# Attention bodies of a two-layer decoder in another order, with the last unit of each attention split in two

## The chip, the cores and the metric

The kernel runs on one Trainium2 chip, on all eight of its cores. Each core takes four of the 32 sequences and works alone: there is no exchange between cores. The metric is the device time of one execution in microseconds (us), set by the slowest core. TensorE (PE) multiplies matrices and turns tiles, VectorE (DVE) and ScalarE (ACT) read the products, GpSimd (POOL) does small work on the side, and SyncE (SP) issues transfers.

## The reference, cut to what matters

Six sublayers, each followed by a residual sum and a norm. The letters A to F name them in the kernel.

```python
x = _layernorm(x + _L0_attn_ref(x, ...))            # A: linear attention, phi = elu + 1
x = _layernorm(x + _L0_xattn_ref(x, ctx, ctx, ...)) # B: softmax attention over the context, causal mask
x = _layernorm(x + _L0_ffn_ref(x, ...))             # C: 2 shared and 4 routed relu experts, top 2 of a softmax gate
x = _layernorm(x + _L1_attn_ref(x, ...))            # D: self attention with rotary embedding, causal mask
x = _layernorm(x + _L1_xattn_ref(ctx, x, mask, ...))# E: attention over the context, relative bias, key mask
x = _layernorm(x + _L1_ffn_ref(x, ...))             # F: one gelu expert, weighted by a softmax router
```

B, D and E each compute `softmax(q k^T + mask) v Wo` with 16 heads of 8 features, over sequences of 64 tokens.

## The kernel before

A core holds 256 tokens as two tiles `t` of 128 (two sequences each), and the 16 heads of an attention as two halves of eight. A **unit** is a tile and a half, (t, half), four to an attention. A unit passes these steps, each a function of an engine's program:

- PE `scores` (L400) multiplies queries by masked keys into the PSUM bank `ps_s[t][half]`; half 0 uses rows 0 to 63 of the array and half 1 rows 64 to 127. A `mask` (L359) or a `seed` (L680, L947) has written the mask or the bias there before.
- DVE `maximum` (L942) and `shift` (L954) take the row maximum of each head and subtract it.
- ACT `exponentiate` (L715); PE `turn_probs` (L420) transposes four pairs of heads into `ps_t[half]`; ACT or DVE copies them to `probsT` (`take_probsT`, L721 and L962); PE `attend` (L432) multiplies them by the values, which carry a column of ones, so that each product holds the denominators too.

When both halves of a tile are attended, DVE `divide_heads` (L880) divides, PE `turn_heads` (L443) turns, ACT `take_headsT` (L726) copies, and PE `project_out` (L447) adds the output projection to what `open_out` (L451) has put into `y_sum[t]` (the residual and a bias). DVE `collect` and `variance` take the statistics of the norm, ACT `deviation` (a logarithm and an exponential; POOL's power for some norms) gives the inverse deviation, DVE `normalize` (L915) writes `x_new`, PE `turn_x` (L355) turns it and ACT `take_xT` (L695) copies it for the next sublayer.

Each engine runs its own list in the order in which it is written, and waits for counters (semaphores) of the others; the order is set by hand, in one `attention_body` for each engine (PE L458, ACT L746, DVE L967), called for B, D and E. D is followed by E in the same body: `following` is E there, and its queries (`project`, `take_q`) and scores stand inside D's body. B is followed by the experts of C, E by those of F (`first_tile`, L557, does four hidden blocks of tile 0 early). `keep_busy` (L297) multiplies a tile that nobody reads, 512 columns at a time, to fill PE's pauses.

At the end `feed_forward_F` (DVE, L1077) computes the router's softmax with POOL's power (`exponentiate_gate`, L1160, `g_exp`), weights the expert's output, and normalizes both tiles; `out` leaves in one transfer for each tile.

Of the kernel before, what the change touches and what calls it, by code (L numbers as in the profile page):

```python
# [9 lines left out]
ALU = mybir.AluOpType  # L10
# [9 lines left out]
P = 128  # L20
# [14 lines left out]
BY_LOG = (1, 2, 3)  # L35
NEG = -(2.0**100)
# [65 lines left out]
def build(nc, x, xT_in, ctxT_in, pack_a, pack_b, pack_c, rows, w_experts, b2_rows, rel_table, key_mask, out):  # L102
    with ExitStack() as ctx:
# [73 lines left out]
        ps_s = [[bank(f"ps_s{t}{i}") for i in range(HALVES)] for t in range(T)]  # L177
# [7 lines left out]
        def names(*which):  # L185
# [13 lines left out]
        s_context_mm, s_kT, s_vBE = names("context_mm", "kT", "vBE")  # L199
# [5 lines left out]
            "proj", "q", "scores", "max", "shifted", "exp", "turned")  # L205
        s_probsT = [sem(f"s_probsT_half{half}") for half in range(HALVES)]
        s_av, s_headsT_mm, s_headsT, s_y = names("av", "headsT_mm", "headsT", "y")
        s_eps, s_log = names("eps", "log_var")
# [87 lines left out]
        def _(pe):  # L296
# [134 lines left out]

            def attend(lay, t, half):  # L432
                pe.wait_ge(s_probsT[half], lay.tile(t))
                if lay is not LAYER_D:
                    pe.wait_ge(s_vBE, (lay is LAYER_E) + 1)
                for i in range(half * PAIRS, (half + 1) * PAIRS):
                    for b in range(BT):
                        mm = pe.matmul(ps_m[t][batch(b), i * 2 * HV:(i + 1) * 2 * HV], probsT[:, t, i, batch(b)],  # L438
                                       v_heads[lay.name][:, t * BT + b, i, :], start=True, stop=True)
# [18 lines left out]
            def attention_body(lay, following=None):  # L458
# [11 lines left out]
                turn_heads(lay, 0)  # L470
                open_out(lay, 0)
                turn_probs(lay, 1, 1)
# [3 lines left out]
                keep_busy(ps_t[0], 2)  # L476
                if following:
                    turn_x(n, 0)
                    turn_heads(lay, 1)
                else:  # L480
                    turn_heads(lay, 1)
                    turn_x(n, 0)
                open_out(lay, 1)
                keep_busy(ps_t[0], 1)
                if following:
                    project(following, 0)
                    project_out(lay, 1)
                    scores(following, 0, 0)
                    scores(following, 0, 1)
                    keep_busy(ps_t[0], 2)  # L490
                    turn_x(n, 1)
                    project(following, 1)
                    for half in range(HALVES):
                        scores(following, 1, half)
                else:
                    if lay is LAYER_E:
                        gate(1, 0)
                    project_out(lay, 1)
# [96 lines left out]
            keep_busy(ps_s[0][0], 2)  # L595
            pe.wait_ge(s_const, 1)
            turn_x(0, 0)
            masks(LAYER_B, 0)
# [3 lines left out]
            scores(LAYER_B, 0, 0)  # L602
            project(LAYER_B, 1)
            scores(LAYER_B, 0, 1)

            pe.wait_ge(s_vBE, 1)
            mask(LAYER_B, 1, 0)
            scores(LAYER_B, 1, 0)
            pe.wait_ge(s_vBE, 2)
            pe.wait_ge(s_kT, 2)  # L610
            mask(LAYER_B, 1, 1)
            scores(LAYER_B, 1, 1)
# [27 lines left out]
        def _(act):  # L640
# [30 lines left out]
            def take_values_B():  # L671
                act.wait_ge(s_zeros, 3)
                take_values("B", ps_s[1][0], 0, BC, s_vBE)

            def take_context_E():
                act.wait_ge(s_context_mm, 2)
                take_values("E", ps_s[1][1], 0, BC, s_vBE)
                act.copy(kT["E"][:], ps_s[1][1][:, N:2 * N]).then_inc(s_kT, 1)

            def seed(t, half):  # L680

                act.wait_ge(s_rel_keys, t + 1)
                act.wait_ge(s_shifted, LAYER_D.unit(t, half))
# [3 lines left out]
            def deviation(n, t):  # L687
# [4 lines left out]
                act.wait_ge(s_log, (n - BY_LOG[0]) * T + t + 1)  # L692
                act.activation(rstd[:, t, :], log_var[:, t, :], ACT.Exp, scale=-0.5).then_inc(s_rstd, 1)
# [21 lines left out]
            def exponentiate(lay, t, half):  # L715
# [3 lines left out]
                               scale=HD**-0.5 if lay is not LAYER_E else 1.0).then_inc(s_exp, 1)  # L719

# [25 lines left out]
            def attention_body(lay, following=None):  # L746
                exponentiate(lay, 0, 0)
                if following:
                    seed(0, 0)
# [4 lines left out]
                exponentiate(lay, 1, 1)  # L754
                take_headsT(lay, 0)
                take_probsT(lay, 1, 1)
# [5 lines left out]
                else:  # L762
                    deviation(lay.norm + 1, 0)
                if following:
                    take_xT(lay.norm + 1, 0)
                take_headsT(lay, 1)
# [567 lines left out]
```

## Time and profile before

| | us |
|---|---|
| Time, median of 3 runs | 97.58 (97.43 to 97.63) |
| The profiled execution | 97.58 |
| its span on the slowest core, core 1 | 95.4 |
| spans of all cores | 94.1 to 95.4 |
| TensorE busy on core 1 | 83.9 |
| VectorE, ScalarE, GpSimd busy | 50.3, 47.6, 23.2 |

The span runs from the first to the last instruction of a core; 2.2 us of the profiled execution lie around it. Times in the rows are counted from the span's start on core 1. Roughly, A ends at 13 us, B takes 13 to 29, C 29 to 52, D 52 to 70, E 70 to 83 and F the rest. TensorE is busy for 88% of the span, yet in B, D, E and F it often is one link of a chain over several engines, so a share alone doesn't say what a step is worth.

### The profile page before, as it was taken

The page shows a single profiled execution, that of the slowest core. Times are in us where ns is not written, and L with a number is a line of the kernel's source. Part 1 is how long each engine was busy: PE and PEld are TensorE (multiplying, and loading weights), DVE is VectorE, ACT ScalarE, POOL GpSimd, SP SyncE. Part 2 cuts the span into 40 slices and gives each one's busy share as a digit, 9 for nine tenths or more (in the row PEclk, how much of TensorE's full clock was granted, in tenths as well). Part 3 has the DMA queues.
Part 4 walks back from the last instruction along what each step waited for, and adds up shares of the span by engine and source line. Part 5 has one row for each costly group of instructions (what it writes and reads, how often), then busy time and mean ns, then how long its engine had stood idle before and what let it go on. Part 6 is the DMA issues. An engine that isn't in the chain of part 4 may idle for free.

```text
span 95.4 us, 1874 instructions; the slowest of 8 cores (94.1 to 95.4 us)
## 1 busy us (share of the span) xinstructions
PE 83.9 (88%) x698; PEld 59.7 (63%) x698; DVE 50.3 (53%) x164; ACT 47.6 (50%) x122; POOL 23.2 (24%) x31
## 2 busy tenths in 40 slices
PE   6998988999999899999999999999895999998400
PEld 2693633247768699999999783467541488586300
DVE  0207892992633039802204665996639676353671
ACT  5033075828446645545552448896562485554200
POOL 7310065000019700000000027980000000129440
PEclk9999999999999999999999999999999999999985
DMA  2899999999800000000000000000000000000001
GB/s 36 163 254 295 254 304 330 304 312 227 227 31 7 0 0 3 0 0 0 7 0 0 0 0 0 0 7 0 0 0 0 0 7 0 0 0 0 0 0 55
DMA packets 3049, 6.73 MB, mean 71 GB/s; under 512 B 353, under 2 KB 1633, under 8 KB 3042
## 3 DMA queue, kind: packets, MB, share of 16 engines
q1 hardware_dynamic: 2754, 6.44, 24.5%
q10 hardware_dynamic: 288, 0.20, 0.7%
q8 instruction: 5, 0.08, 0.3%
q14 instruction: 2, 0.02, 0.1%
HBM read 6.50 MB, written 0.13 MB: 70 GB/s over the span
## 4 chain that ended last, share of the span: by engine, by line
PE 67%; DVE 17%; POOL 5%; issue 5%; ACT 4%; POOLq 1%; ACTq 0%
PE ps_s L537 9%; PE ps_s L415 8%; PE ps_s L553 6%; PE ps_m L438 6%; PE ps_s L300 4%; PE ps_t L429 4%; PE ps_m L553 4%; POOL g_exp L1164 3%; PE ps_m L300 3%; DVE x_new L917 2%; DVE row_max L944 2%; PE ps_s L528 2%; DVE heads L886 2%; PE ps_t L553 2%; PE ps_m L372 2%
## 5 line engine op out<-in xcount | busy, mean ns | idle before, releaser
L743 ACT ACTIVATE shifted<-ps_s,pc 128x256 f32<-128x256 f32 (+1 forms) x36 | 14.5, 425 | 11.7 <-PE ps_s L537 8.0
L537 PE MATMUL ps_s<-xT,w_ff 128*128 128x256 f32 x40 | 11.9, 380 | 0.0
L944 DVE TENSOR_REDUCE row_max<-ps_s 128x8 f32<-128x512 f32 x12 | 8.2, 686 | 4.2 <-PE ps_s L415 4.2
L1147 POOL TENSOR_TENSOR rstd<-var_eps,minus_half 128x1 f32<-128x1 f32 x6 | 3.4, 568 | 25.7 <-DVE var_eps L899 25.6
L958 DVE TENSOR_TENSOR shifted<-ps_s,row_max 128x512 f32<-128x512 f32 x12 | 8.3, 691 | 0.4
L553 PE MATMUL ps_s<-w_ff,shifted 128*128 128x128 f32 x48 | 8.1, 281 | 0.1
L553 PEld LDWEIGHTS ps_s<-w_ff,shifted 128*128 128x128 f32 x48 | 7.4, 191 | 1.0 <-ACT shifted L743 0.5
L1189 POOL TENSOR_TENSOR k_heads_D<-qkT,pa 128x512 f32<-128x512 f32 x2 | 2.1, 1050 | 24.4 <-DVE qkT L939 24.4
L718 ACT ACTIVATE probs<-shifted 128x512 f32<-128x512 f32 x12 | 7.2, 629 | 1.0 <-DVE shifted L958 0.8
L429 PE MATMUL ps_t<-pa,probs 128*128 128x128 f32 x48 | 7.5, 278 | 0.2 <-ACT probs L718 0.2
L1198 POOL TENSOR_TENSOR rel_keys<-rel,key_neg 128x1024 f32<-128x1024 f32 x2 | 4.6, 2346 | 12.0 <-DMA rel<-in_rel_table 12.0
L723 ACT COPY probsT<-ps_t 128x512 f32<-128x512 f32 x9 | 5.3, 587 | 4.4 <-PE ps_t L429 4.3
L415 PE MATMUL ps_s<-k_heads_B,qT 64*64 64x512 f32 x32 | 6.7, 613 | 0.8 <-ACT qT L704 0.4
L429 PEld LDWEIGHTS ps_t<-pa,probs 128*128 128x128 f32 x48 | 5.5, 140 | 2.1 <-ACT probs L718 1.2
L300 PE MATMUL ps_s<-nothing 128*128 128x512 bf16 x14 | 5.4, 506 | 0.9 <-POOL nothing L1202 0.9
L537 PEld LDWEIGHTS ps_s<-xT,w_ff 128*128 128x128 f32 x40 | 6.1, 192 | 0.0
L528 PE MATMUL ps_s<-xT,w_ff 128*128 128x128 f32 x32 | 5.3, 287 | 0.4 <-issue 0.4
L553 PEld LDWEIGHTS ps_m<-w_ff,shifted 128*128 128x128 f32 x32 | 4.8, 191 | 0.4
L553 PE MATMUL ps_m<-w_ff,shifted 128*128 128x128 f32 x32 | 4.9, 274 | 0.0
L528 PEld LDWEIGHTS ps_s<-xT,w_ff 128*128 128x128 f32 x32 | 4.2, 191 | 1.0 <-issue 0.6
L300 PE MATMUL ps_m<-nothing 128*128 128x512 bf16 x15 | 4.7, 381 | 0.0
L553 PE MATMUL ps_t<-w_ff,shifted 128*128 128x128 f32 x32 | 4.6, 283 | 0.1
(175 smaller groups left out, 155.4 us busy)
## 6 DMA issues: line engine op xcount, KB each, us to landing
w_ff<-in_w_experts SPq DMA_DIRECT2D x7, 512.0 KB, 12.2
pc<-in_pack_c SPq DMA_DIRECT2D x1, 605.0 KB, 9.4
rel<-in_rel_table SPq DMA_DIRECT2D x2, 256.0 KB, 15.5
b<-in_b_rows SPq DMA_DIRECT2D x1, 448.0 KB, 15.8
pb<-in_pack_b SPq DMA_DIRECT2D x1, 289.5 KB, 5.0
pa<-in_pack_a SPq DMA_DIRECT2D x1, 204.5 KB, 3.8
pb<-in_pack_b SPq DMA_DIRECT2D x1, 128.5 KB, 4.2
xT<-in_xT SPq DMA_DIRECT2D x1, 128.0 KB, 2.7
```

The costliest lines, as they stand in the source:

```text
L300: pe.matmul(bank_[:], nothing[:].broadcast_to([P, P]), nothing[:].broadcast_to([P, 512]), start=True, stop=True)
L415: mm = pe.matmul(ps_s[t][half][batch(b), :], q[rows_, batch(b)], k_heads[lay.name][rows_, t * BT + b, :, :], start=False, stop=True, skip_ ...
L429: mm = pe.transpose(ps_t[half][:, i * P:(i + 1) * P], probs[:, t, first:first + 2, :], ident)
L438: mm = pe.matmul(ps_m[t][batch(b), i * 2 * HV:(i + 1) * 2 * HV], probsT[:, t, i, batch(b)], v_heads[lay.name][:, t * BT + b, i, :], start= ...
L528: pe.matmul(h_bank[j % 3][:, tok(t)], w1(expert(f, 0), j), xT[:, 1 + 3 * f, tok(t)], start=True, stop=True).then_inc(s_mm1, 1)
L537: pe.matmul(h_bank[j % 3][:, 0:N], w1(e, j % FB), xT[:, 1 + 3 * f, :], start=True, stop=True)\
L553: pe.matmul(acc_bank[group][t][:, t * D:(t + 1) * D], h[:, (f * C_BLOCKS + j) % RING, tok(t)], w2(e, j % FB), start=first and (t == 0 or g ...
L718: act.activation(probs[:, t, some, :], shifted[:, t, some, :], ACT.Exp, scale=HD**-0.5 if lay is not LAYER_E else 1.0).then_inc(s_exp, 1)
L723: act.copy(probsT[:, t, half * PAIRS:(half + 1) * PAIRS, :], ps_t[half][:])\
L743: act.activation(h[:, k % RING, some], h_bank[j % 3][:, some], ACT.Relu if f == 0 else ACT.Gelu, bias=W("C_b1" if f == 0 else "F_b1")[:, j ...
L944: dve.tensor_reduce(row_max[:, t, half * HH:(half + 1) * HH], ps_s[t][half][:].rearrange("p (h k) -> p h k", k=S), AX.X, ALU.max).then_inc ...
L958: dve.tensor_tensor(shifted[:, t, some, :], ps_s[t][half][:].rearrange("p (h k) -> p h k", k=S), row_max[:, t, some].unsqueeze(2).broadcas ...
```

## The change

Seven things are done together.

1. In B the two halves' scores of a tile stand next to each other on PE, and the masks ahead of them. The values of B's context are copied by DVE (`take_values_B`), and those of E by ACT earlier.
2. DVE's `maximum` takes both halves of a tile in one instruction of 1024 elements (two banks, declared as one tensor), and waits for the second half's scores. The two `shift` follow it.
3. The last unit (1, 1) is exponentiated in two pieces of 256 elements, turned in two (two transposes into `ps_t[1]`, two into `ps_s[1][1]`), copied by ACT and DVE, and attended behind two waits.
4. PE's body: `turn_last_probs` stands ahead of `open_out`, `project_out` of tile 1 ahead of what follows the attention, `turn_heads` of tile 1 ahead of `turn_x`, and there are fewer `keep_busy`.
5. ACT's body from D to E: the seeds stand elsewhere, and `take_q` of E's tile 1 behind the first exponential of E. One matmul on PE (`s_marked`) goes ahead of a seed.
6. DVE divides tile 1 before it normalizes tile 0 in D; E's `router_shift` of tile 0 stands ahead of the statistics of tile 1.
7. In F, DVE goes through tile 0 up to `normalize` and then through tile 1. The last inverse deviation is ACT's logarithm and exponential, behind a table load, in place of POOL's power.

```diff
 # PE
+            def turn_last_probs(lay):
+                pe.wait_ge(s_exp_early, lay.a + 1)
+                pe.wait_ge(s_probsT[1], lay.tile(0))
+                for i in range(2):
+                    mm = pe.transpose(ps_t[1][:, i * P:(i + 1) * P], probs[:, 1, HH + 2 * i:HH + 2 * i + 2, :], ident)
+                mm.then_inc(s_turned_early, 1)
+                pe.wait_ge(s_exp, lay.unit(1, 1))
+                for i in range(2):
+                    mm = pe.transpose(ps_s[1][1][:, i * P:(i + 1) * P], probs[:, 1, HH + 2 * i + 4:HH + 2 * i + 6, :],
+                                      ident)
+                mm.then_inc(s_turned, 1)
...
-                keep_busy(ps_m[0], 2)
+                if lay is not LAYER_E:
+                    keep_busy(ps_m[0], 2 if lay is LAYER_B else 3)
                 turn_probs(lay, 0, 0)
-                keep_busy(ps_m[1], 2)
+                keep_busy(ps_m[1], 1)
                 turn_probs(lay, 0, 1)
                 keep_busy(ps_m[1], 1)
                 attend(lay, 0, 0)
                 attend(lay, 0, 1)
                 turn_probs(lay, 1, 0)
                 turn_heads(lay, 0)
+                turn_last_probs(lay)
                 open_out(lay, 0)
-                turn_probs(lay, 1, 1)
                 project_out(lay, 0)
                 attend(lay, 1, 0)
                 attend(lay, 1, 1)
...
+                turn_heads(lay, 1)
                 open_out(lay, 1)
-                keep_busy(ps_t[0], 1)
+                turn_x(n, 0)
+                project_out(lay, 1)
 # ACT
+            def exponentiate_last(lay):
+                act.wait_ge(s_shifted, lay.unit(1, 1))
+                for i in range(2):
+                    some = slice(HH + 4 * i, HH + 4 * i + 4)
+                    act.activation(probs[:, 1, some, :], shifted[:, 1, some, :], ACT.Exp,
+                                   scale=HD**-0.5 if lay is not LAYER_E else 1.0)\
+                        .then_inc(s_exp if i else s_exp_early, 1)
+            def take_last_probsT(lay):
+                act.wait_ge(s_turned_early, lay.a + 1)
+                act.copy(probsT[:, 1, PAIRS:PAIRS + 2, :], ps_t[1][:, 0:2 * P]).then_inc(s_probsT_early, 1)
...
                 exponentiate(lay, 0, 0)
-                if following:
-                    seed(0, 0)
+                if lay is LAYER_E:
+                    take_q(LAYER_E, 1)
                 exponentiate(lay, 0, 1)
...
             feed_forward(1)
+            act.preload_act_table_set("natural_log_exp_and_others")
+            deviation(*LAST)
 # DVE
+            def maximum(lay, t):
+                dve.wait_ge(s_scores, lay.unit(t, 1))
+                dve.tensor_reduce(row_max[:, t, :], ps_s_tile[t][:].rearrange("p (h k) -> p h k", k=S), AX.X, ALU.max)\
+                    .then_inc(s_max, 1)
...
                 take_probsT(lay, 1, 0)
+                dve.wait_ge(s_turned, lay.unit(1, 1))
+                dve.tensor_copy(probsT[:, 1, PAIRS + 2:, :], ps_s[1][1][:, 0:2 * P].rearrange("p (i n) -> p i n", n=P))\
+                    .then_inc(s_probsT[1], 1)
                 dve.wait_ge(s_y, lay.tile(0))
...
+                divide_heads(1, lay)
+                normalize(n, 0, y_sum[0])
                 if lay is LAYER_D:
                     seed(1, 0)
+                if lay is LAYER_E:
+                    router_shift(0)
                 dve.wait_ge(s_y, lay.tile(1))
                 collect(n, 1, y_sum[1])
                 variance(n, 1)
-                if lay is LAYER_D:
-                    maximum(LAYER_E, 0, 0)
                 normalize(n, 1, y_sum[1])
```

The first place is PE's list in B, from the turn of A's output (L357) to the first fill behind the scores. Before:

```order
L357 MATMUL ps_m<-pa,x_new 128x128
L362 MATMUL ps_s<-causal,id 128x512 x2
L372 MATMUL ps_m<-xT,pb 128x128
L357 MATMUL ps_m<-pa,x_new 128x128
L415 MATMUL ps_s<-k_heads_B,qT 64x512 x2
L372 MATMUL ps_m<-xT,pb 128x128
L415 MATMUL ps_s<-k_heads_B,qT 64x512 x2
L362 MATMUL ps_s<-causal,id 128x512
L415 MATMUL ps_s<-k_heads_B,qT 64x512 x2
L362 MATMUL ps_s<-causal,id 128x512
L415 MATMUL ps_s<-k_heads_B,qT 64x512 x2
```

and of the change (L361 is `turn_x`, L366 `mask`, L376 `project`, L419 `scores`, L304 `keep_busy`):

```order
L366 MATMUL ps_s<-causal,id 128x512 x2
L304 MATMUL ps_t<-nothing 128x512
L361 MATMUL ps_m<-pa,x_new 128x128
L376 MATMUL ps_m<-xT,pb 128x128
L361 MATMUL ps_m<-pa,x_new 128x128
L419 MATMUL ps_s<-k_heads_B,qT 64x512 x4
L376 MATMUL ps_m<-xT,pb 128x128
L366 MATMUL ps_s<-causal,id 128x512 x2
L419 MATMUL ps_s<-k_heads_B,qT 64x512 x4
```

Scores that stood in four groups of two matmuls stand in two groups of four, and nothing else stands between the halves of a tile.

The second place is ACT's list where D passes into E: the end of D's body from the last logarithm on, and E's first exponentials and copies (L697 and L724 are `take_xT`, L704 and L731 `take_q`). Before:

```order
L691 ACTIVATE log_var<-mean_var,eps 128x1
L693 ACTIVATE rstd<-log_var 128x1
L697 COPY xT<-ps_m 128x128
L704 COPY qT<-ps_m 128x128
L718 ACTIVATE probs<-shifted 128x512 x2
L723 COPY probsT<-ps_t 128x512 x2
L718 ACTIVATE probs<-shifted 128x512 x2
```

and of the change:

```order
L714 ACTIVATE log_var<-mean_var,eps 128x1
L719 ACTIVATE rstd<-log_var 128x1
L724 COPY xT<-ps_m 128x128
L745 ACTIVATE probs<-shifted 128x512
L731 COPY qT<-ps_m 128x128
L745 ACTIVATE probs<-shifted 128x512
L764 COPY probsT<-ps_t 128x512 x2
L745 ACTIVATE probs<-shifted 128x512
L753 ACTIVATE probs<-shifted 128x256 x2
```

The copy of E's tile 1 queries moves behind E's first exponential.

The third place is the end of DVE's list, F's router weight of tile 1 and the last norm (L1034 and L1082 begin a `router_weight`, L1085 and L1131 apply it). Before:

```order
L1034 TENSOR_REDUCE g_sum<-g_exp 128x1
L1036 RECIPROCAL g_inv<-g_sum 128x1
L1038 TENSOR_SCALAR g_probs<-g_exp,g_inv 128x1
L1041 SCALAR_TENSOR_TENSOR y_F<-b,g_probs,x_new 128x128
L1085 SCALAR_TENSOR_TENSOR y_F<-ps_t,g_probs,y_F 128x128
L891 BN_STATS stats<-y_F 128x6
L895 BN_AGGR mean_var<-stats 128x2
L899 TENSOR_SCALAR var_eps<-mean_var 128x1
L1085 SCALAR_TENSOR_TENSOR y_F<-ps_t,g_probs,y_F 128x128
L891 BN_STATS stats<-y_F 128x6
L895 BN_AGGR mean_var<-stats 128x2
L899 TENSOR_SCALAR var_eps<-mean_var 128x1
```

and of the change:

```order
L1131 SCALAR_TENSOR_TENSOR y_F<-ps_t,g_probs,y_F 128x128
L929 BN_STATS stats<-y_F 128x6
L933 BN_AGGR mean_var<-stats 128x2
L937 TENSOR_SCALAR var_eps<-mean_var 128x1
L958 TENSOR_SCALAR x_new<-y_F,mean_var,rstd 128x128
L1082 TENSOR_REDUCE g_sum<-g_exp 128x1
L1084 RECIPROCAL g_inv<-g_sum 128x1
L1086 TENSOR_SCALAR g_probs<-g_exp,g_inv 128x1
L1089 SCALAR_TENSOR_TENSOR y_F<-b,g_probs,x_new 128x128
L1131 SCALAR_TENSOR_TENSOR y_F<-ps_t,g_probs,y_F 128x128
L929 BN_STATS stats<-y_F 128x6
L933 BN_AGGR mean_var<-stats 128x2
```

Tile 0's norm with its `normalize` (L958) now stands ahead of tile 1's router weight.

## Rows read from the trace of the kernel before

**Rows 1.** The page: its head, and the granted TensorE clock in 40 slices
```profile
span 95.4 us, 1874 instructions; the slowest of 8 cores (94.1 to 95.4 us)
...
PEclk9999999999999999999999999999999999999985
```

**Rows 2.** The chain of waits, core 1, B: start us, us, what
```profile
12.84 0.53 DVE k_heads_B L924 x2
...
15.36 1.08 PE ps_s L415 x4
...
19.51 1.01 PE ps_s L415 x4
20.52 0.54 PE ps_m L300 x2
21.06 0.44 PE ps_t L429 x4
...
23.74 0.27 DVE den_inv L884
...
26.74 0.27 DVE den_inv L884
```

**Rows 3.** VectorE in order of time, core 1, B and D
```profile
16.49 0.69 DVE L944 TENSOR_REDUCE row_max<-ps_s 128x8 f32<-128x512 f32 x1 [1.83 <-PE ps_s L415]
17.21 0.69 DVE L958 TENSOR_TENSOR shifted<-ps_s,row_max 128x512 f32<-128x512 f32 x1
...
61.82 0.68 DVE L944 TENSOR_REDUCE row_max<-ps_s 128x8 f32<-128x512 f32 x1
```

**Rows 4.** The chain of waits, core 1, D and E
```profile
61.22 0.70 DVE shifted L958
61.94 0.64 ACT probs L718
62.62 0.66 PE ps_t L429 x4
...
63.49 1.13 PE ps_m L438 x32
64.65 0.27 DVE den_inv L884
...
70.19 1.10 PE ps_s L415 x6
...
73.58 0.28 ACT qT L704
73.90 1.19 PE ps_s L415 x8
...
78.31 0.27 DVE den_inv L884
...
81.31 0.27 DVE den_inv L884
```

**Rows 5.** ScalarE in order of time, core 1, B
```profile
21.53 0.59 ACT L723 COPY probsT<-ps_t 128x512 f32<-128x512 f32 x1 [1.54 <-PE ps_t L429]
```

**Rows 6.** The chain of waits, core 1, end of E and F
```profile
83.34 0.34 PE ps_m L449 x2
...
87.67 1.65 POOL g_exp L1164
...
90.25 0.35 DVE y_F L1085
...
91.41 0.56 POOL rstd L1147
...
93.05 0.35 DVE x_new L917
```

**Rows 7.** Transfers of the experts' weights: the five late ones, and time to landing
```profile
L284 SPq DMA_DIRECT2D w_ff<-in_w_experts x5: 612/639/1049, 7.0 to 10.1; - x5
...
DMA to landing us min/median/max: 7.0/12.2/14.0
```

More of the change, by code:

```diff
@@ L35 @@
 BY_LOG = (1, 2, 3)
+LAST = (5, 1)
 NEG = -(2.0**100)
@@ L602, in _ @@
             scores(LAYER_B, 0, 0)
+            scores(LAYER_B, 0, 1)
             project(LAYER_B, 1)
-            scores(LAYER_B, 0, 1)
-            pe.wait_ge(s_vBE, 1)
+            pe.wait_ge(s_vB, 1)
             mask(LAYER_B, 1, 0)
-            scores(LAYER_B, 1, 0)
-            pe.wait_ge(s_vBE, 2)
+            pe.wait_ge(s_vE, 1)
             pe.wait_ge(s_kT, 2)
             mask(LAYER_B, 1, 1)
-            scores(LAYER_B, 1, 1)
+            for half in range(HALVES):
+                scores(LAYER_B, 1, half)
             attention_body(LAYER_B)
@@ L682, in seed @@
                 act.wait_ge(s_rel_keys, t + 1)
+                if t and half:
+                    act.wait_ge(s_marked, 1)
                 act.wait_ge(s_shifted, LAYER_D.unit(t, half))
@@ L763, in attention_body @@
                     deviation(lay.norm + 1, 0)
+                take_headsT(lay, 1)
+                take_xT(lay.norm + 1, 0)
                 if following:
-                    take_xT(lay.norm + 1, 0)
-                take_headsT(lay, 1)
-                if not following:
-                    take_xT(lay.norm + 1, 0)
-                if following:
+                    seed(1, 1)
                     take_q(following, 0)
-                    seed(1, 1)
-                if not following:
+                else:
                     act.wait_ge(s_pc, 16)
-                    for j in range(2):
+                    for j in range(3):
                         activate(lay is LAYER_E, j, t=0)
@@ L778, in attention_body @@
                 if not following:
-                    for j in range(2, HALF_BLOCKS):
-                        activate(lay is LAYER_E, j, t=0)
+                    activate(lay is LAYER_E, 3, t=0)
                 take_xT(lay.norm + 1, 1)
-                if following:
-                    take_q(following, 1)
             def take_gate():
@@ L804, in _ @@
             take_xT(0, 1)
-            take_values_B()
+            take_context_E()
             take_q(LAYER_B, 1)
-            take_context_E()
             attention_body(LAYER_B)
@@ L927, in mask_keys_B, with take_values_B @@
                     last.then_inc(s_kh["B"], 1)
+            def take_values_B():
+                dve.wait_ge(s_context_mm, 1)
+                for odd in range(2):
+                    rows_ = slice(odd * S, (odd + 1) * S)
+                    last = dve.tensor_copy(v_heads["B"][rows_, :, :, odd * HV:odd * HV + HD],
+                                           ps_s[1][0][rows_, 0:N].rearrange("p (b i m) -> p b i m", b=BC, m=HD))
+                last.then_inc(s_vB, 1)
             def rope_products(t, i):
@@ L954, in shift @@
             def shift(lay, t, half):
-                dve.wait_ge(s_max, lay.unit(t, half))
+                dve.wait_ge(s_max, lay.tile(t))
                 some = slice(half * HH, (half + 1) * HH)
@@ L968, in attention_body @@
                 for t in range(T):
+                    maximum(lay, t)
                     for half in range(HALVES):
-                        if lay is not LAYER_E or t + half:
-                            maximum(lay, t, half)
                         shift(lay, t, half)
@@ L1077, in feed_forward_F @@
             def feed_forward_F():
-                for t in range(T):
-                    router_shift(t)
+                router_shift(1)
                 for t in range(T):
                     router_weight(t)
-                for t in range(T):
                     dve.wait_ge(s_sum_F[t], 1)
@@ L1090, in feed_forward_F @@
                     variance(5, t)
-                for t in range(T):
                     normalize(5, t, y_F[:, t, :])
@@ L1218, in _ @@
             exponentiate_gate()
-            for t in range(T):
-                deviation(5, t)
+            deviation(5, 0)
 def constants():
```

81 lines of the change are left out of this document (43 added, 38 removed).

## The prediction

> **What bounds the kernel now.** I read the page first, then the chain of waits from B to the end, then each engine in order of time around the places that the change touches. The page says that TensorE is busy nearly throughout and that its granted clock is full until the last two of 40 slices [rows 1]. The chain says more: in C it is TensorE alone, and nothing there is edited. In B, D, E and F it goes round the engines, and there the order of the lists decides.
>
> In B the chain stays on TensorE from the first scores at 15.36 through the last of four such groups at 19.51 (1.01 to 1.08 each), a fill of 0.54 and the turns, to the first division at 23.74 [rows 2]. VectorE meanwhile has idled 1.83 before its first maximum at 16.49 [rows 3]. So B's bound is TensorE's order, not VectorE's work. In E one row holds all the scores of a tile: eight matmuls in 1.19, where B needs 1.08 for four [rows 2, 4]. The two halves use different rows of the array, and in E nothing stands between them: they run side by side. That is the largest thing in this trace.
>
> The sum is made against the profiled execution's 97.58, which is also the median of the three runs; 2.2 of it lie around the span and stay.
>
> **B, scores to first division.** The normalize of tile 0 stands behind one masking instruction instead of two, which take 0.53 together [rows 2]: the first scores start 0.25 earlier, at 15.11. Step by step from there:
> - The maximum starts 1.13 later, as before (15.36 to 16.49) [rows 2, 3], at 16.24, but then both halves are done.
> - The maximum of 1024 elements is nowhere in the trace. One of 512 lasts 0.69, and the step from one 512 instruction to the next independent one is 0.60 (61.22 to 61.82) [rows 3, 4]. So it costs 1.20 to 1.38; I take 1.25 to the next start, since the lower figure is a step and this one has a dependent behind it. First shift 17.49, second 0.60 later, 18.09.
> - Shift to exponential is 0.72 (61.22 to 61.94), exponential to turn 0.68 (61.94 to 62.62) [rows 4]. The first half's turn starts at 18.89, lasts 0.44 on TensorE, a fill 0.27 [rows 2], so the second half's starts at 19.60.
> - A turn to its end is 0.66 [rows 4]; the copy 0.59 and a hand-over of 0.04 [rows 5]; the second half of attend 0.59, being the 1.16 from 63.49 to 64.65 [rows 4] less half of its 1.13. First division: 19.60 + 0.66 + 0.63 + 0.59 = 21.48, against 23.74.
>
> That is **2.3** gained. VectorE's new copies of B's values (two of at most 0.69, the price of 512 elements [rows 3]) lie in its idle 1.83; without that cover they would cost up to 1.4. ScalarE's context copies move ahead of tile 1's queries, which VectorE does not need before 18.7 (17.49 + 2 x 0.60).
>
> **The last unit in halves.** From the first division to the second it is 3.00, in B (23.74 to 26.74) and E (78.31 to 81.31) alike [rows 2, 4]. In between lie the division, the turn of the heads, their copy, the projection and attend. The old turn of the last unit, 0.44 on TensorE [rows 2], stands before the projection, but the projection waits for the heads' copy anyway. So I give the halves 0.1 in B and 0.1 in E, **0.2** in all; nothing (they add an instruction on each of three engines, covered by the 0.57 that attend of the first half takes) and 0.44 each are the bounds. Behind the second division of B there is one fill less, and the third hidden block is ahead of the logarithm: **0.1**, between 0 and 0.27.
>
> **D.** Tile 1 is divided ahead of tile 0's normalize, so E's first scores come earlier than 70.19 [rows 4]. I take 0.3, because ScalarE now does a seed ahead of the heads' copy and another ahead of the queries. But E's second scores wait for `take_q`, which now stands behind E's first exponential, and that waits for both halves: 69.9 + 1.13 + 1.25 + 0.72 = 73.0, the exponential 0.64 less its overlap, 0.6, and 0.32 from query copy to scores (73.58 to 73.90) [rows 4]: 73.9, where they are now. D's gain is **0**; bounds 0 and 0.7 (if the first scores came 1.0 earlier).
>
> **E, second scores to first division.** 73.90 + 1.13 for the scores, a turn 0.44, a fill 0.27, turn, copy and half of attend (0.66 + 0.63 + 0.59): 77.62 against 78.31 [rows 2, 4, 5]. **0.7** gained, by the two fills ahead of the turns and one between them that are gone. VectorE would be free at 73.90 + 1.13 + 1.25 + 0.60 + 0.60 = 77.48, 0.14 earlier; with the maximum at 1.38 it is just as late.
>
> **F.** The projection of tile 1 (0.34 [rows 6]) now stands ahead of the router's product, in the time in which TensorE waits for a copy: **0.2** of the 0.34. The router's shift of tile 0 ahead of the statistics frees POOL's first power, but the second, at 87.67, must still wait for tile 1's shift. At the end there is a trade. Tile 0's last product and norm, 1.16 from 90.25 to 91.41, no longer lie in tile 1's way; instead tile 1's router weight now queues on VectorE behind a normalize that waits for POOL's power (0.56) and takes 0.35 [rows 6]. I take **0** between a gain of 1.1 and a loss of 0.9. The table load and the logarithm stand behind ScalarE's last activation, where it has nothing else to do until the statistics of tile 1 come. The matmul for `s_marked` takes the place of a fill.
>
> **Sum.** 2.3 + 0.2 + 0.1 + 0 + 0.7 + 0.2 + 0 = 3.5, and 97.58 - 3.5 = **94.1**. Its own range is 93.2 to 94.9: the maximum's 0.13 in B and the same in E, and about half of D's and F's bounds.
>
> **The rivals.**
> - *The clock falls once in E.* By the working above TensorE ends E's first scores at 71.0 (69.9 + 1.1), has some 1.2 of turn, projection and fills, and its next scores at 73.9: a pause of some 1.6. The granted clock is full through every pause of today's trace, and falls to 1.2 GHz only in the last slices, behind the last matmul [rows 1]; that speaks against it. If E's scores (1.19) and two turns (0.44 each) ran at the lower level, they would take twice as long [rows 2, 4]: at most 2.1, and about half of it where the fall comes late, so 95.2 to 96.2. The Trainium skill (TensorE: Matmul & The Clock Gate, What's actually happening) has the throttled state as the default that activity releases; by that rule fewer fills are a danger by themselves.
> - *B's halves do not run side by side.* Then the maximum, which waits for both, comes 1.0 later (a group's 1.01 [rows 2]): 95.1. Against it stands the row of eight in E, with the same shapes.
> - *C waits for its weights.* B would gain 2.5 and C give them back: 96.6. Against it: the last weights are issued at 10.1 and land at most 14.0 later, at 24.1 [rows 7], 2 ahead of an earlier C, which begins near 29 in the table and would near 26.5.
> - *Nothing comes of it:* B's saving is lost in a wait that the working lacks, such as E's early context copies on ScalarE delaying B's queries by 2: 97.5.
> - *Slower than before:* the clock falls in E's pause and stays down to the last matmul. The pieces of E's chain alone, scores 1.19, four turns of 0.44, two attends of 1.13, fills of 0.54 and a projection of 0.34, are 6.1 [rows 2, 4, 6]; doubled they give 97.58 - 3.5 + 6.1 = 100.2. It decides once 3.5 of those 6.1 run at the lower level.
>
> **How the numbers follow.** Chances: forecast 68, clock once 14, no side by side 5, weights 4, nothing 4, slower 5 of 100. The range 93.2 to 95.7 takes in the forecast, the second rival and about half of the first, 80 in 100. This measurement tells 0.2% (0.2 us) from no change. Faster by more than that are the forecast and the first three rivals, 0.91; within it 0.04; slower 0.05.
>
> **What would show it.** B's scores in two rows of eight matmuls, 1.1 to 1.2 each; B's first division near 21.5 and C's first full hidden block 2.5 earlier. E's first division 3.2 earlier than its 78.31, the query copy of E's tile 1 starting right behind an exponential, and TensorE idle ahead of the scores for more than a microsecond at full clock. Two halves of the last unit's copies done before attend asks for them. On VectorE a stall ahead of tile 0's last normalize, and the last x_new near 89.6. The prediction is wrong if B's second division is not some 2.4 earlier, if a stretch of E shows a lower clock on a slow core, or if the end of F moves by itself by over half a microsecond.

## The result and the profile after

| | before | after |
|---|---|---|
| Time, median of five runs each, us | 97.57 (97.43 to 97.63) | 95.03 (94.52 to 95.8) |
| Ratio, 95% interval | | 0.974 (0.972 to 0.976) |
| The profiled execution, us | 97.58 | 94.96 |
| its span on the slowest core | 95.4 (core 1) | 93.0 (core 2) |
| TensorE, VectorE, ScalarE, GpSimd busy | 83.9, 50.3, 47.6, 23.2 | 80.1, 51.6, 48.2, 22.6 |

Faster by 2.5 us, where 3.5 was forecast. The time lies inside the range 93.2 to 95.7, and just above the forecast's own range, which ended at 94.9. Core 2 of after and core 1 of before reach A's last products at the same time (the first of them at 9.65 and 9.66), so their rows can be held against each other as they stand.

First the page's head and the granted clock, which answer to [rows 1]:

```profile
span 93.0 us, 1862 instructions; the slowest of 8 cores (92.0 to 93.0 us)
...
PEclk9999999999999999999999999999999999999955
```

The clock is again full up to the last two slices. In this execution no core's clock fell in E: all eight have E's second scores in 1.19.

The chain of waits in B (start us, us, what), for [rows 2, 3]:

```profile
15.17 1.22 PE ps_s L419 x8
16.41 1.23 DVE row_max L994
...
19.07 0.66 PE ps_t L433 x4
19.73 0.21 PE ps_m L304
19.95 0.44 PE ps_t L433 x4
20.38 0.22 PE ps_m L304
20.60 1.13 PE ps_m L460 x32
21.75 0.27 DVE den_inv L922
...
24.76 0.27 DVE den_inv L922
```

The scores are one row of eight in 1.22, and the chain now leaves TensorE for VectorE and ScalarE, where before it stayed on TensorE to 23.74. The first division is 1.99 earlier. From the first to the second it is 3.01, against 3.00 before. The maximum of 1024 elements takes 1.23 here and 1.22 on the page's average:

```profile
L994 DVE TENSOR_REDUCE row_max<-ps_s 128x16 f32<-128x1024 f32 x6 | 7.3, 1220 | 3.3 <-PE ps_s L419 3.3
```

The chain from D to E's second scores, for [rows 4]:

```profile
62.65 0.27 DVE den_inv L922
...
65.66 0.27 DVE den_inv L922
...
68.15 1.20 PE ps_s L419 x8
69.38 1.23 DVE row_max L994
...
71.36 0.63 ACT probs L745
71.99 0.16 ACT qT L731
72.19 1.20 PE ps_s L419 x8
```

D's first division is 2.00 earlier than before (64.65), its second 2.55 earlier (68.21 before). Yet E's first scores are only 2.04 earlier. They don't wait for tile 1's division: they wait for tile 0's `x_new`, its turn, copy and projection, and the copy of the queries. VectorE in order of time before (core 1):

```profile
67.89 0.41 DVE L917 TENSOR_SCALAR x_new<-ps_m,mean_var,rstd 128x128 f32<-128x128 f32 x1 [0.77 <-ACT rstd L693]
68.21 0.25 DVE L884 RECIPROCAL den_inv<-ps_m 128x16 f32<-128x16 f32 x1
```

and after (core 2), with ScalarE's inverse deviation of tile 0 in the first line:

```profile
65.54 0.20 ACT L719 ACTIVATE rstd<-log_var 128x1 f32<-128x1 f32 x1
```

```profile
65.66 0.26 DVE L922 RECIPROCAL den_inv<-ps_m 128x16 f32<-128x16 f32 x1 [0.54 <-PE ps_m L460]
...
66.16 0.40 DVE L958 TENSOR_SCALAR x_new<-ps_m,mean_var,rstd 128x128 f32<-128x128 f32 x1
```

`x_new` now stands behind the division. The inverse deviation is done at 65.74, and before, `x_new` followed it by 0.04, so it starts some 0.38 later than it could: 3.51 behind D's first division, where it was 3.24. Then the queries' projection (L372, now L376) follows the copy of what it reads by 0.14 in place of 0.45, as the turn of tile 1's heads, `open_out` and a fill no longer stand between. The two cancel but for 0.04. Before (ScalarE's copy, TensorE's projection):

```profile
68.72 0.27 ACT L697 COPY xT<-ps_m 128x128 f32<-128x128 f32 x1 [0.87 <-PE ps_m L357]
```

```profile
69.44 0.39 PE L372 MATMUL ps_m<-xT,pc 128*128 128x128 f32 x2
```

and after, with `project_out` (L471) ahead of it:

```profile
66.99 0.27 ACT L724 COPY xT<-ps_m 128x128 f32<-128x128 f32 x1
```

```profile
67.08 0.49 PE L471 MATMUL ps_m<-pc,headsT 128*128 128x128 f32 x2
67.40 0.39 PE L376 MATMUL ps_m<-xT,pc 128*128 128x128 f32 x2
```

`project_out` costs the queries 0.14 at most, since the copy ends only at 67.26.

E from its second scores on, TensorE and then VectorE in order of time:

```profile
72.19 1.19 PE L419 MATMUL ps_s<-k_heads_B,qT 64*64 64x512 f32 x8 [1.54 <-ACT qT L731]
```

```profile
73.42 1.23 DVE L994 TENSOR_REDUCE row_max<-ps_s 128x16 f32<-128x1024 f32 x1 [1.50 <-PE ps_s L419]
74.68 1.29 DVE L1008 TENSOR_TENSOR shifted<-ps_s,row_max 128x512 f32<-128x512 f32 x2
75.99 0.26 DVE L922 RECIPROCAL den_inv<-ps_m 128x16 f32<-128x16 f32 x1
```

TensorE idles 1.54: the query copy (71.99 in the chain) stands behind the exponential in ScalarE's list. From the scores to the division it is now 3.80 (72.19 to 75.99), against 4.41 before. VectorE has no idle time ahead of the division, and TensorE's attend ends within 0.02 of VectorE's shift (75.95 and 75.97), so both bound it.

The end, again from the chain (for [rows 6]):

```profile
85.07 1.65 POOL g_exp L1210
...
87.69 0.35 DVE x_new L958
...
90.53 0.34 DVE x_new L958
```

The last `x_new` is 2.52 earlier than before.

### The profile page after: what moved, and what is told of

It reads as the page before. It is cut to its first block, busy times and chain, and to the rows that moved or that the text cites. A ratio compares the mean times of both kernels' runs of the same rounds, so it can differ in the third digit from the quotient of the medians.

```text
span 93.0 us, 1862 instructions; the slowest of 8 cores (92.0 to 93.0 us)
## 1 busy us (share of the span) xinstructions
PE 80.1 (86%) x691; PEld 58.7 (63%) x691; DVE 51.6 (56%) x162; ACT 48.2 (52%) x126; POOL 22.6 (24%) x30
## 4 chain that ended last, share of the span: by engine, by line
PE 67%; DVE 16%; ACT 7%; issue 4%; POOL 2%; POOLq 1%; ACTq 0%
PE ps_s L561 9%; PE ps_s L577 6%; PE ps_m L460 6%; DVE row_max L994 5%; PE ps_s L419 5%; PE ps_s L304 5%; PE ps_m L577 4%; PE ps_t L577 3%; PE ps_t L433 3%; DVE shifted L1008 3%; ACT probs L745 3%; PE ps_s L552 3%; PE ps_m L471 2%; POOL g_exp L1210 2%; DVE heads L924 2%
## 5 line engine op out<-in xcount | busy, mean ns | idle before, releaser
L994 DVE TENSOR_REDUCE row_max<-ps_s 128x16 f32<-128x1024 f32 x6 | 7.3, 1220 | 3.3 <-PE ps_s L419 3.3
L1008 DVE TENSOR_TENSOR shifted<-ps_s,row_max 128x512 f32<-128x512 f32 x12 | 7.7, 685 | 0.2
L745 ACT ACTIVATE probs<-shifted 128x512 f32<-128x512 f32 x9 | 5.6, 631 | 3.6 <-DVE shifted L1008 3.6
L419 PE MATMUL ps_s<-k_heads_B,qT 64*64 64x512 f32 x32 | 4.8, 610 | 2.1 <-ACT qT L731 1.5
L433 PE MATMUL ps_t<-pa,probs 128*128 128x128 f32 x36 | 5.7, 281 | 0.6 <-ACT probs L745 0.4
L433 PEld LDWEIGHTS ps_t<-pa,probs 128*128 128x128 f32 x36 | 4.0, 140 | 2.9 <-ACT probs L745 2.5
L304 PE MATMUL ps_s<-nothing 128*128 128x512 bf16 x12 | 4.8, 527 | 0.9 <-POOL nothing L1248 0.9
L714 ACT ACTIVATE log_var<-mean_var,eps 128x1 f32<-128x1 f32 x7 | 2.0, 293 | 6.2 <-DVE mean_var L933 3.8
L1104 DVE SCALAR_TENSOR_TENSOR y_C<-ps_m,g_weights,y_C 128x128 f32<-128x128 f32 x4 | 1.2, 348 | 5.9 <-PE ps_m L577 5.9
```

The source lines that it names most:

```text
L304: pe.matmul(bank_[:], nothing[:].broadcast_to([P, P]), nothing[:].broadcast_to([P, 512]), start=True, stop=True)
L419: mm = pe.matmul(ps_s[t][half][batch(b), :], q[rows_, batch(b)], k_heads[lay.name][rows_, t * BT + b, :, :], start=False, stop=True, skip_ ...
L433: mm = pe.transpose(ps_t[half][:, i * P:(i + 1) * P], probs[:, t, first:first + 2, :], ident)
L745: act.activation(probs[:, t, some, :], shifted[:, t, some, :], ACT.Exp, scale=HD**-0.5 if lay is not LAYER_E else 1.0).then_inc(s_exp, 1)
L994: dve.tensor_reduce(row_max[:, t, :], ps_s_tile[t][:].rearrange("p (h k) -> p h k", k=S), AX.X, ALU.max)\
L1008: dve.tensor_tensor(shifted[:, t, some, :], ps_s[t][half][:].rearrange("p (h k) -> p h k", k=S), row_max[:, t, some].unsqueeze(2).broadcas ...
```

## The experiments

Theory 1, from the two traces: B's scores side by side carry 2.0 of the 2.5; the fewer fills give 0.6 in E, the query copy behind E's exponential takes it back in part, and the rest of the change is worth little. The rivals: the gain of 2.0 comes from the rest of B (the maximum, the order of the body), the halves carry E's gain, or E's pause costs clock. Where runs are told by landmarks, times are counted from B's first division, since cores enter B up to 2.7 us apart.

**B's scores alone**: the kernel before with point 1 of the change and nothing else. The place of the scores is shown; the masks ahead of them, VectorE's earlier `x_new` (one masking instruction ahead of it instead of two) and the copies of the context's values come with it.

```diff
             scores(LAYER_B, 0, 0)
+            scores(LAYER_B, 0, 1)
             project(LAYER_B, 1)
-            scores(LAYER_B, 0, 1)
...
-            scores(LAYER_B, 1, 0)
...
-            scores(LAYER_B, 1, 1)
+            for half in range(HALVES):
+                scores(LAYER_B, 1, half)
```

> The kernel before with point 1 alone (B's halves next to each other, masks ahead, VectorE copies B's values). Theory 1, B's side-by-side scores carry most of the gain: first scores at 15.2, first maximum at 16.4, the second half's exponential near 19.2, its turn near 19.9, B's first division near 21.7 instead of 23.74, and all behind it moves along: 95.5 to 95.8 us. Rival, the gain comes from the merged maximum, the fewer fills and the halved last unit, and the scores' place matters only together with them: B's first division after 23, 96.8 to 97.6 us.

Measured: 95.23 (95.09 to 95.37), ratio 0.979 (0.975 to 0.982). Counted from the first of A's last products, B's first division comes as in after (12.11 and 12.10 us later; 14.08 before), with two maxima of 512. So this one point carries 2.0 of the 2.5 by the rows, 2.1 by the medians. From there its last `x_new` is 69.29 later, in after 68.78: all the rest of the change together is worth 0.5.

**B's scores serial again**, in the changed kernel:

```diff
             scores(LAYER_B, 0, 0)
-            scores(LAYER_B, 0, 1)
             project(LAYER_B, 1)
+            scores(LAYER_B, 0, 1)
```

(and the second tile's likewise, each half behind its mask).

> The changed kernel with B's scores one half after the other again, as before (projection and masks between them), all else as changed. Theory 1: the maximum, which now waits for both halves, starts 1.3 later, the turns wait for the last scores, B's first division comes 1.6 later (near 23.4): 96.4 to 96.8 us. Rival (the other parts carry the gain): 95.0 to 95.4 us.

The profiled execution took 97.59. The chain has the four groups back (the first and the last are shown), and B's first division comes 13.68 after the first of A's last products, 1.58 later than in after, as expected:

```profile
14.65 1.08 PE ps_s L419 x4
...
18.80 1.01 PE ps_s L419 x4
...
22.81 0.27 DVE den_inv L922
```

So of point 1's 2.0 the place of the scores, undone by itself, is 1.6.

The rest was not expected. Five of its cores (0, 1, 5, 6, 7; spans 95.1 to 95.6) lost the full clock behind E's pause; three (2, 3, 4) did not and ended at 93.4 to 94.2. Core 7 on TensorE, in order of time and then in stretches of 2 us (busy, granted clock as a share of 2.4 GHz, DMA, GB/s):

```profile
73.26 1.88 PE L419 MATMUL ps_s<-k_heads_B,qT 64*64 64x512 f32 x8 [1.54 <-ACT qT L731]
```

```profile
72.00:74.00 2.00, 0.74 (x6) 0.90 0.00 0
74.00:76.00 2.00, 2.00 (x13) 0.50 0.00 0
76.00:78.00 2.00, 2.00 (x24) 0.74 0.00 0
```

The eight matmuls take 1.88 in place of 1.19, the clock is at 1.2 GHz (0.50) in the stretch behind them, and scores to division takes 5.43 (73.26 to 78.69) in place of 3.80: 1.6 for one fall. Three more executions stood at 102.5 to 103.6, with one core at 100.5 to 101.5 and a mean clock of 0.92; no trace of them exists, so where that core lost its clock stays open, and no ratio is drawn from this kernel.

**E's queries early**: ScalarE copies them where it did before, ahead of E's first exponential.

```diff
                 exponentiate(lay, 0, 0)
-                if lay is LAYER_E:
-                    take_q(LAYER_E, 1)
                 exponentiate(lay, 0, 1)
...
                 take_xT(lay.norm + 1, 1)
+                if following:
+                    take_q(following, 1)
```

> The changed kernel with the query copy of E's tile 1 ahead of E's first exponential again. Theory 1, the copy's place cost E what the change gained there: the copy at 70.5 instead of 71.9, E's second scores near 70.8 instead of 72.19, VectorE goes from its shifts straight into the second maximum (71.85 instead of 73.42), E's first division near 74.5: 93.4 to 93.8 us. Rival, the second scores are not on the path, or what follows waits for something else (the key masks, the seeds): 94.8 to 95.1 us.

Measured: 93.59 (93.1 to 93.67, and one execution at 95.29 with one core 1.7 behind the rest), ratio 0.960 (0.955 to 0.964). On its slowest core the scores follow at once:

```profile
67.77 1.19 PE L419 MATMUL ps_s<-k_heads_B,qT 64*64 64x512 f32 x8
...
70.42 1.19 PE L419 MATMUL ps_s<-k_heads_B,qT 64*64 64x512 f32 x8
```

2.65 lie between them in place of 4.04, and the last `x_new` is 1.26 earlier. That is more than the 0.5 which all points but the first bring together.

**Two maxima of 512** again, each followed by its shift:

```diff
                 for t in range(T):
-                    maximum(lay, t)
                     for half in range(HALVES):
+                        maximum(lay, t, half)
                         shift(lay, t, half)
```

> The changed kernel with one maximum of 512 elements for each half again. Theory 1, the merged maximum saves VectorE 0.2 a tile but delays the first exponential by 0.5, and in E the queries wait for that exponential: B and D within 0.1, E's second scores 0.5 earlier, E's first division 0.3 to 0.5 earlier: 94.5 to 94.8 us. Rival, VectorE is the bound and the merge pays: B and E 0.2 later each, 95.2 to 95.5 us.

Measured: 94.09 (94.02 to 94.14), ratio 0.966 (0.963 to 0.969), better than expected. B's and D's first divisions do not move (0.02); E's second scores and all behind them are 0.55 earlier. VectorE in E (its slowest core):

```profile
69.32 0.69 DVE L994 TENSOR_REDUCE row_max<-ps_s 128x8 f32<-128x512 f32 x1
70.05 0.69 DVE L1008 TENSOR_TENSOR shifted<-ps_s,row_max 128x512 f32<-128x512 f32 x1
...
72.73 0.69 DVE L994 TENSOR_REDUCE row_max<-ps_s 128x8 f32<-128x512 f32 x1 [0.67 <-PE ps_s L419]
```

The first shift starts 0.73 behind the first maximum instead of 1.26, so the exponential, and behind it the query copy, come that much sooner. In D the merged maximum is 0.06 ahead. So merging costs 0.5 where a copy stands behind the first exponential, and gives next to nothing elsewhere.

**The last unit whole**: one exponential, one turn, one copy (by ScalarE), one wait in attend, in the places that the halves have.

```diff
-                exponentiate_last(lay)
+                exponentiate(lay, 1, 1)
...
-                turn_last_probs(lay)
+                turn_probs(lay, 1, 1)
```

> The changed kernel with the last unit whole again (one exponential, four transposes in the new place ahead of the output's opening, one copy on ScalarE, one wait). Theory 1, the halves are worth nothing, since the projection of tile 0 waits for the copy of the heads and both copies of the last unit are done before attend asks: first to second division of B and E stay at 3.0, 94.9 to 95.2 us. Rival, the prediction's 0.2 for the halves (up to 0.44 for each of the layers): 95.2 to 95.9 us.

Measured: 95.7 (95.02 to 95.93), ratio 0.980 (0.976 to 0.984). On a core that kept its clock, core 0, the first to the second division takes 3.00 in B, 3.01 in D and 2.94 in E, as with halves (3.01, 3.01, 2.94). The halves are worth nothing. What the profiled execution (95.89) lost lies on core 5, whose clock fell in E: its scores took 1.64 in place of 1.19, and it ended at 93.7, the others at 91.7 to 92.9. The other three executions above 95.5 each have one such core, at 93.5 to 93.7 with a mean clock of 0.975, and the two near 95.0 have none; without traces that is read as the same, not shown.

**F's normalizes last**: VectorE weights both tiles before it normalizes either, as before; the last inverse deviation stays ScalarE's.

```diff
                     variance(5, t)
+                for t in range(T):
                     normalize(5, t, y_F[:, t, :])
```

> The changed kernel with F's two normalizes behind both tiles' statistics, so that tile 0's stands in the wait for tile 1's deviation. Theory 1, today the router weight of tile 1 queues behind a normalize that waits for POOL's power: without it the sum of tile 1 starts where POOL's second power ends, the last x_new comes 0.9 to 1.0 earlier: 94.0 to 94.2 us. Rival, the two transfers of the output then leave close together and the last lands later, or POOL's last power is late for tile 0: 94.7 to 95.1 us.

Measured: 94.54 (93.87 to 94.8), ratio 0.969 (0.966 to 0.973). VectorE at the end, on core 4, which kept its clock:

```profile
88.67 0.32 DVE L958 TENSOR_SCALAR x_new<-y_F,mean_var,rstd 128x128 f32<-128x128 f32 x1
89.41 0.34 DVE L958 TENSOR_SCALAR x_new<-y_F,mean_var,rstd 128x128 f32<-128x128 f32 x1 [0.42 <-ACT rstd L719]
```

In after the first of these two stood at 87.69 and waited 0.67 for POOL's power, with tile 1's weighting queued behind it:

```profile
87.69 0.35 DVE L958 TENSOR_SCALAR x_new<-y_F,mean_var,rstd 128x128 f32<-128x128 f32 x1 [0.67 <-POOL rstd L1193]
...
90.53 0.34 DVE L958 TENSOR_SCALAR x_new<-y_F,mean_var,rstd 128x128 f32<-128x128 f32 x1 [0.66 <-ACT rstd L719]
```

Undone, that gives 1.0 (67.76 in place of 68.78 from B's first division to the last `x_new`). The median shows half of it, since on cores 1 and 6 the clock fell in E (scores 1.49 and 1.70), and they were the last.

**Both**, queries early and normalizes last:

> Both: queries of E's tile 1 copied ahead of E's first exponential, and F's normalizes last. Theory 1, the two lie behind each other on the chain and add: 1.4 and 0.9 from 95.0 give 92.5 to 92.8 us. Rival, the end of F is then bound by something else (POOL's first power and the shift of the router): 93.2 to 93.6 us.

Measured: 92.64 (92.21 to 92.87), ratio 0.950 (0.947 to 0.953), 2.4 below the changed kernel. All eight cores have scores of 1.19 in E.

**The same with two maxima of 512:**

> As the one with both, and with one maximum of 512 for each half. Theory 1, the 0.7 to 0.8 that the two maxima gave were the queries' wait in E; with the queries early VectorE is the bound there and two maxima cost 0.2 a tile: 92.6 to 93.2 us, not faster than with the merged one. Rival, the merged maximum is dear by itself (the first exponential of every tile comes 0.5 later): 91.8 to 92.3 us.

Measured: 92.46 (92.26 to 93.84), ratio 0.950 (0.946 to 0.953): no difference. With the queries early nothing of consequence waits behind the merged maximum.

**E's pause filled**: four more products that nobody reads, in the changed kernel, and together with F's normalizes last.

```diff
                     project(following, 1)
-                    keep_busy(ps_t[0], 1)
+                    keep_busy(ps_t[0], 5)
```

> The changed kernel with four more of the 512-column matmuls that nobody reads, behind the projection of E's second queries, so that TensorE's pause of 1.54 ahead of E's second scores shrinks to about 0.5. Theory 1 (the pause lets the granted clock fall on some cores in some executions, and only then): no core shows a lower clock or scores of eight over 1.25 in E; the chain itself is as in the changed kernel, since the fills end before the queries are copied; the runs lie closer together than the changed kernel's 94.5 to 95.8: 94.5 to 95.0. Theory 2 (the clock falls for reasons outside this pause): the same scatter, some runs up to 95.8.

> The same four matmuls together with F's two normalizes last. Without the fills that order gave 94.54 (93.87 to 94.8), and one or two cores showed a lower clock in E. Theory 1 (the pause is the cause of the fall): no fall, 93.7 to 94.0 in nearly all runs. Theory 2 (another cause): 94.5 again, with scores of eight at 1.6 or more on some core.

Measured: 94.71 (94.29 to 95.04), ratio 0.973 (0.970 to 0.975), and 93.69 (93.61 to 93.95 but for the profiled execution, whose core 6 entered B at least 1.6 us behind the others: 95.56), ratio 0.962 (0.961 to 0.964), against 94.54 without the fills. In both profiles all eight cores have scores of 1.19 in E. Core 2 of the first, in order of time:

```profile
69.79 1.25 PE L304 MATMUL ps_t<-nothing 128*128 128x512 bf16 x5
71.71 1.19 PE L419 MATMUL ps_s<-k_heads_B,qT 64*64 64x512 f32 x8 [0.67 <-ACT qT L731]
```

The chain is that of after to a hundredth (68.77 and 68.78 from B's first division to the last `x_new`). Theory 1 holds for the clock. In the five kernels profiled with the pause of 1.54 (after, serial, whole, normalizes last, and the old fills below) it fell on 11 of 40 cores; with an idle time of 0.90 (two maxima) on none of 8, of 0.67 (here) on none of 16, of 0.36 or less (the six other profiles, before among them) on none of 48. So the fall in E comes with the long pause, but not every time; what decides between cores stays open.

**The fills ahead of the turns as before:**

```diff
-                if lay is not LAYER_E:
-                    keep_busy(ps_m[0], 2 if lay is LAYER_B else 3)
+                keep_busy(ps_m[0], 2)
                 turn_probs(lay, 0, 0)
-                keep_busy(ps_m[1], 1)
+                keep_busy(ps_m[1], 2)
```

> The changed kernel with the fills ahead of the turns as they were before: two ahead of the first turn in B, D and E (now two, three and none) and two between the first turns (now one). Theory 1 (the 0.6 that E gained between its second scores and its first division are the fills): E's first division 4.3 to 4.4 after its second scores in place of 3.80, B's and D's first division at most 0.3 later; 95.4 to 95.9 in all. Theory 2 (that piece of E is bound by VectorE, the fills lie in TensorE's waits): 3.8 to 3.9, and the time of the changed kernel within 0.2.

Measured: 96.4 (95.57 to 97.15), ratio 0.988 (0.983 to 0.992). On core 0, with full clock, the division in E comes 4.41 after the second scores (71.77), exactly as before the change, and VectorE waits for it again:

```profile
76.18 0.26 DVE L921 RECIPROCAL den_inv<-ps_m 128x16 f32<-128x16 f32 x1 [0.63 <-PE ps_m L460]
```

B's and D's first divisions are 0.2 later each. So the fills are E's 0.6. The median stands above the expected 95.4 to 95.9 because cores 1, 4 and 7 lost the full clock behind the pause, fills and all. On core 1, whose scores start at 71.65:

```profile
72.00:74.00 2.00, 2.00 (x12) 0.65 0.00 0
74.00:76.00 2.00, 2.00 (x9) 0.50 0.00 0
76.00:78.00 2.00, 2.00 (x40) 1.00 0.03 8
```

Fills behind the pause did not keep the clock; fills in it did.

**The version with both, without the two fills around the second turn:**

```diff
-                keep_busy(ps_m[1], 1)
                 turn_probs(lay, 0, 1)
-                keep_busy(ps_m[1], 1)
                 attend(lay, 0, 0)
```

> The version with E's queries early and F's normalizes last (92.64), now also without the two fills of 512 columns that stand ahead of the second turn and ahead of attend in B, D and E. Theory 1 (in B and D TensorE's own list, turn, fill, turn, fill, attend, sets the first division, and each fill counts its 0.21; in E VectorE's second shift ends at the same time as attend, so nothing is won there): B's and D's first division 0.15 to 0.25 earlier each, behind the second half's exponential, E unchanged: 92.2 to 92.4. Theory 2 (the fills only cover waits for the copies): 92.6 as before. If the clock needs the fills, some core shows turns of twice their length in B, D or E, and the time is above 93.

Measured: 92.66 (92.02 to 93.63), ratio 0.948 (0.945 to 0.951), no difference in time to 92.64. The chain is 0.2 shorter (0.06 in B, 0.1 in D, 0.05 in E), a third of what theory 1 gave for B; the scatter between executions hides it. The fills mostly covered waits.

## Why the prediction came out 1.0 too far

The direction, the place and the mechanism of the main term held. That the time lies in the range is in part luck: the range went past the forecast's own 94.9 to take in two rivals (no side by side, a fall of the clock), which the profiled execution doesn't show, and what filled it are terms that came out too small. The terms, with what they measured (before against after, differences of the same landmarks):

| Step | forecast | measured |
|---|---|---|
| B, scores to first division | 2.3 | 1.99 |
| The halves, B and E | 0.2 | 0.05 (B -0.01, E 0.06); the whole unit gives the same |
| Behind B's second division | 0.1 | 0.0 |
| D and E's second scores | 0 | -0.3 |
| E, second scores to first division | 0.7 | 0.61 |
| F: `project_out`, up to tile 1's `g_exp`; the end | 0.2; 0 | 0.22; -0.07 |
| Sum | 3.5 | 2.5 |

- **B.** The side-by-side scores did what the row of eight in E had promised, 1.20 to 1.22 [rows 4]. The term is 0.3 too large. The maximum started 1.24 after the scores, not 1.13: eight matmuls end 0.11 later than four, and the wait of before was read from a group of four. The first scores started 0.06 later than forecast. The last 0.1 lies between the first turn (19.07) and the division: the working had attend bound by the second half's copy, but TensorE's own list, turn, fill, turn, fill, attend, ran through without a gap (without the two fills, 0.06 of it came back). The merged maximum, the dearest unknown, cost 1.26 to the next start; 1.25 was taken. B's second division came 1.98 earlier, not some 2.4: one of the prediction's own signs of being wrong.
- **The halves: mis-sized.** They were given 0.1 each because their turns leave TensorE earlier. Nothing waited for those turns: the heads' copy and the projection ahead of attend set the second division, as the prediction itself noted.
- **D: this step failed.** It forecast E's first scores 0.3 earlier and E's second where they were. The first came 0.04 earlier, counted from D's first division. The forecast took tile 1's early division for a gain of these scores. They wait for tile 0's `x_new`, which the division now holds back on VectorE: it starts 0.27 later, and the way behind it, 0.31 shorter, makes up for that. ScalarE's seeds, which were to take 0.7 of the gain, are not on this way (the last of them ends at 67.75, the projection that the query copy waits for at 67.79). No run puts the division back by itself, so this cause is read from the rows and not tested. The second scores then came 0.33 later than before, counted from the first. The wait behind the exponential had been found and priced rightly (4.0 apart forecast, 4.04 measured), but its start was 0.3 too early. Undoing the place of the query copy (E's queries early) gave 1.26.
- **E.** 0.61 of the 0.7; the fills that are gone are the whole of it, as the run with the old fills shows. VectorE, which was given 0.14 of slack, had none: its shift runs into the division, and ends within 0.02 of attend.
- **F.** The trade at the end came out at -0.07 where 0 was taken (from tile 1's `g_exp` to the last `x_new` 5.45 against 5.38), and its two sides are now known: with the normalizes last it is 4.43, so the order of the normalizes takes 1.0 and the rest of point 7 gives some 0.9. VectorE's stall ahead of tile 0's last normalize, 0.67, is there as forecast.
- **The rivals.** "B's halves do not run side by side" and "C waits for its weights" are out: B's gain stands undiminished in C (2.0 earlier at the first full hidden block, 29.67 against 31.64). "The clock falls once in E" was priced at 95.2 to 96.2 and given 14 in 100. It did not happen in the profiled execution, but it does happen: the variants lost 1.5 to 1.6 on a core by it, and the changed kernel's own slowest execution, 95.8, has one core at 93.7 with a clock of 0.959, where the other cores of its die have 0.987 or more; without a trace that is read as the same, not shown. The Trainium skill's section on the clock gate ("TensorE: Matmul & The Clock Gate", What's actually happening) calls the throttled state the default that activity releases; the runs agree in so far as fills inside the pause kept the full clock (16 of 16 cores). "Slower, the clock down to the end" did not occur in the changed kernel; the serial variant's three executions with a core at 100.5 to 101.5 may be it, without a trace.

## What to carry to other kernels

Where two halves of the array can work side by side, look at what the order puts between them: a projection and two masks between them here were worth 1.6 of 2.5 us, and a row of the same trace had the price. When work is moved ahead of something, ask for each engine what it now stands behind: the division moved early in D holds back the normalize that the next scores wait for, and the query copy moved behind an exponential cost 1.3. A change that gains can hold terms of both signs; undoing its parts one by one found a version 2.4 us faster than the change.

## What the runs showed of the hardware

- Eight matmuls of 64 rows by 512 columns on the two halves of the array take 1.19, four on one half 1.00 to 1.08: the second half costs 0.1 to 0.2.
- A maximum over 1024 elements in two banks takes 1.22, one over 512 0.69. With the shifts of both halves a tile takes VectorE 2.47 merged (16.41 to 18.88 in B) and 2.66 with two maxima (16.24 to 18.90), but the merged tile's first shift starts 0.53 later behind its maximum.
- Behind an idle stretch of 1.54 on TensorE the granted clock fell to half on some cores of a chip and not on others, in the same execution, with the same instructions: on five of eight in one profile, three in another, two, one, and none in after. It fell only when TensorE was busy again, 0.2 to 1.0 us after the scores' start (from the granted clock in slices of 0.5 us). The stretch at half clock lasted 3 to 4 us and cost 1.5 to 1.6 us each time.
